# Tree attention as one pipeline over all items: three score half-steps in a ring, one numerator and one denominator bank, normalising on GpSimd

**Profiler page.** How to read it: one execution, slowest core, us unless ns; L and a number is a source line. 1 busy time by engine, 2 the same in 40 slices (tenths; PEclk the granted TensorE clock), 3 DMA queues, 4 the chain that set the end, 5 groups by cost and what they waited for, 6 DMA issues and landing times. The chain is left out here.

```text
span 1963.2 us, 31322 instructions
## 1 busy us (share of the span) xinstructions
PE 1780.8 (91%) x10965; PEld 813.9 (41%) x11006; DVE 1410.8 (72%) x1631; ACT 1033.9 (53%) x1198; POOL 270.0 (14%) x324
## 2 busy tenths in 40 slices
PE   7888599999999999999779999898899699999997
PEld 5666322222222222222245555555554444444443
DVE  3877378788887887788534855765676578888885
ACT  1655377777787777777222222323222256655654
POOL 2220000000000000000012211312211112322223
PEclk9999799999999999999889999999999899999999
DMA  7564464150514314150101101101100201111110
GB/s 245 172 198 130 131 164 92 38 118 11 123 40 88 85 48 93 36 139 15 53 25 47 68 22 46 67 21 46 68 22 0 65 22 43 48 48 43 43 43 33
DMA packets 122134, 139.31 MB, mean 71 GB/s; under 512 B 13131, under 2 KB 86859, under 8 KB 122085
## 3 DMA queue, kind: packets, MB, share of 16 engines
q1 hardware_dynamic: 118245, 126.07, 22.8%
q0 software_dynamic: 3840, 12.59, 2.2%
HBM read 96.68 MB, written 41.94 MB: 71 GB/s over the span
## 5 line engine op out<-in xcount | busy, mean ns | idle before, releaser
L780 ACT ACTIVATE probs<-psum 128x1024 f32<-128x1024 f32 (+3 forms) x640 | 544.0, 895 | 172.9 <-PE psum L730 97.9
L801 DVE TENSOR_TENSOR probs<-probs,probs 128x2048 f32<-128x2048 f32 (+3 forms) x240 | 447.4, 1864 | 139.3 <-ACT probs L780 82.0
L727 PE MATMUL psum<-queryT,keyT 128*128 128x512 f16 (+3 forms) x1280 | 337.0, 352 | 37.8 <-ACT probs L780 21.4
L742 PE MATMUL psum<-probs,value 128*32 128x512 f32 (+3 forms) x2560 | 299.2, 541 | 0.0
L727 PEld LDWEIGHTS psum<-queryT,keyT 128*128 128x128 f16 x1280 | 98.1, 97 | 404.7 <-ACT probs L780 273.5
L1363 PE MATMUL psum<-ternaryT,xqT 128*128 128x512 bf16 x992 | 236.5, 382 | 3.4 <-ACT xqT L1414 1.8
L1216 DVE TENSOR_TENSOR soft<-psum,cap 128x1232 f32<-128x1232 f32 x32 | 46.1, 1440 | 136.8 <-PE psum L1089 135.5
L1363 PEld LDWEIGHTS psum<-ternaryT,xqT 128*128 128x128 bf16 x1024 | 98.1, 99 | 109.2 <-issue 3.0
L393 PE MATMUL psum<-w_vz,xT 128*128 128x296 f32 x512 | 134.0, 415 | 5.9 <-ACT xT L471 5.9
L1126 ACT ACTIVATE softT<-psum 77x2048 f32<-77x2048 f32 x32 | 59.8, 1869 | 140.5 <-PE psum L1093 140.5
L1144 POOL TENSOR_TENSOR rstd<-moments,eps 128x4 f32<-128x4 f32 x16 | 3.2, 200 | 903.4 <-DVE moments L1196 903.4
(11 more groups left out here) (122 smaller groups left out, 2277.6 us busy)
## 6 DMA issues: line engine op xcount, KB each, us to landing
keyT<-feat_d SPq DMA_DIRECT2D x128, 128.0 KB, 3.3
queryT<-feat_d SPq DMA_DIRECT2D x64, 256.0 KB, 4.9
xs<-in_x SPq DMA_DIRECT2D x8, 1024.0 KB, 6.0
v_d<-vs SPq DMA_DIRECT2D x32, 256.0 KB, 6.0
feat_d<-featT SPq DMA_DIRECT2D x8, 1024.0 KB, 4.4
value<-v_d SPq DMA_DIRECT2D x32, 256.0 KB, 5.4
ctxT_d<-ctxT SPq DMA_DIRECT2D x32, 256.0 KB, 2.4
tree_ctxT<-ctxT_d SPq DMA_DIRECT2D x8, 1024.0 KB, 5.2
```

Source lines behind the costliest of these rows:

```text
L727: last = nc.tensor.matmul(psum[:, h, q0:CH], keyT[:, kt // NT, h, (kt % NT) * P:(kt % NT + 1) * P], queryT[:, qc, h, q0:CH], start=True, s ...
L742: last = nc.tensor.matmul(psum[32 * h:32 * h + 32, NUM[qc % 2], q0:CH], value[:, kt // NT, kt % NT, 32 * h:32 * h + 32], p[:, h, q0:CH], s ...
L780: nc.scalar.activation(probs[g % 2][kt % NT][:, 2 * u:2 * u + 2, q0:CH], psum[:, 2 * u:2 * u + 2, q0:CH], ACT.Exp, scale=1.0 / DEPTH).then ...
L801: ins = nc.vector.tensor_tensor(p[0][:, :, q0:CH], p[0][:, :, q0:CH], p[t][:, :, q0:CH], ALU.add)
```

**Timings so far.**

| what | value |
|---|---|
| time, median of 3 runs | 1964.78 us (1964.36 to 1968.24) |
| the profiled execution: span of its trace (no time of its own is recorded beside it) | 1963.2 us |
| first exponential starts / last one starts (of 640) | 248.76 us / 950.43 us |
| ScalarE, line 780 (exponentials), whole span | 544.0 us busy, x640 |
| VectorE, line 801 (sums of probabilities) | 447.4 us busy, x240 |
| VectorE, line 809 (reciprocals) | 107.3 us busy, x32 |
| 300 to 900 us: TensorE clock granted | 1.00 |
| 450 to 900 us: TensorE's weight loads for scores waiting for ScalarE | 175.3 us (266 times) |
| 450 to 900 us: ScalarE idle before an exponential, waiting for scores | 99.0 us (169 times) |

**Reference program.**

```python
paths = sigmoid(x @ Wp + bp).reshape(B, T, H, 5).transpose(0, 2, 1, 3)
pq, pk = paths[:, :, :, None, :], paths[:, :, None, :, :]
agree = pq * pk + (1.0 - pq) * (1.0 - pk)
sim = cumprod(agree, axis=-1).sum(axis=-1) / 5
sim = where(causal_mask, -inf, sim)
attn = softmax(sim, axis=-1)
ctx = einsum('bhqk,bhkd->bhqd', attn, V)      # then @ Wo, residual, layer norm
```

**Patch.** The scores go through a ring of three half-steps (six banks) in place of two halves (four banks), so that a half is written once the half three before has been exponentiated. Numerators and denominators have one bank each in place of two. TensorE's order in a slot becomes both score halves of step n, the weighing of step n-2 and, every fourth slot, the denominators of the group that ended three steps before. ScalarE copies the finished numerators out of PSUM to SBUF; VectorE takes the reciprocal; GpSimd multiplies the two in SBUF. The steps of the next item follow those of this item without a gap in the order of any engine: the loop runs over 7 items, shifted by four steps, and the last item is written out behind it.

```diff
--- before.py
+++ after.py
@@ -648,12 +648,14 @@
         scored = Steps(sem("scored"), 2 * len(STEPS))
         exped = Steps(sem("exped"), 2 * len(STEPS))
         pv_done = Steps(sem("pv_done"), len(STEPS))
+        num_kept = Steps(sem("numerators_kept"), QC)
         summed = Steps(sem("probs_summed"), len(GROUPS))
         den_done = Steps(sem("den_done"), len(GROUPS))
+        inverted = Steps(sem("den_inverted"), QC)
         normed = Steps(sem("ctx_normed"), QC)
         chain = sem("attention_chain")
-        NUM, DEN = (4, 5), (6, 7)
-        LAG, DEN_LAG = 1, 3
+        HALVES, NUM, DEN = 3, 6, 7
+        LAG, DEN_LAG, AHEAD = 2, 3, 4
         psum = core.psum
         block = stack.enter_context(nc.Block())
@@ -664,6 +666,27 @@
         def group_of(n):
             qc, kt = STEPS[n]
             return GROUPS.index((qc, kt // NT))
+        def last_of(qc):
+            return STEPS.index((qc, NT * (qc + 1) - 1))
+        def places(n, u):
+            first_bank = 2 * ((2 * n + u) % HALVES)
+            return psum[:, first_bank:first_bank + 2, :]
+        def run(eng, at):
+            for n in range(AHEAD):
+                at(0, n, False)
+            with eng.Fori(0, ITEMS - 1) as j:
+                for n in range(AHEAD, len(STEPS) + AHEAD):
+                    at(j, n, True)
+            for n in range(AHEAD, len(STEPS) + AHEAD):
+                at(ITEMS - 1, n, False)
         @block.sync
         def _(sp):
@@ -719,15 +742,18 @@
                 qc, kt = STEPS[n]
                 q0 = first(qc, kt)
+                half = 2 * n + u
                 if kt == 0 and u == 0:
                     pe.wait_ge(loaded[qc], (j + 1) * (16 * LOADS))
-                pe.wait_ge(exped.sem, exped.part(j, 2 * n + u - 1))
-                for h in (2 * u, 2 * u + 1):
+                pe.wait_ge(exped.sem, exped.part(j, half - 1 if half < 2 else half - 2))
+                to = places(n, u)
+                for e in range(2):
+                    h = 2 * u + e
                     diagonal = kt >= NT * qc
-                    last = nc.tensor.matmul(psum[:, h, q0:CH], keyT[:, kt // NT, h, (kt % NT) * P:(kt % NT + 1) * P],
+                    last = nc.tensor.matmul(to[:, e, q0:CH], keyT[:, kt // NT, h, (kt % NT) * P:(kt % NT + 1) * P],
                                             queryT[:, qc, h, q0:CH], start=True, stop=not diagonal)
                     if diagonal:
-                        last = nc.tensor.matmul(psum[:, h, q0:q0 + P], core.causal[:], core.identity16[:],
+                        last = nc.tensor.matmul(to[:, e, q0:q0 + P], core.causal[:], core.identity16[:],
                                                 start=False, stop=True)
                 last.then_inc(scored.sem, 1)
@@ -737,86 +763,126 @@
                 p = probs[group_of(n) % 2][kt % NT]
                 pe.wait_ge(exped.sem, exped.part(j, 2 * n + 2))
                 if kt == 0:
-                    pe.wait_ge(normed.sem, normed.part(j, qc - 1))
+                    pe.wait_ge(num_kept.sem, num_kept.part(j, qc))
                 for h in range(4):
-                    last = nc.tensor.matmul(psum[32 * h:32 * h + 32, NUM[qc % 2], q0:CH],
+                    last = nc.tensor.matmul(psum[32 * h:32 * h + 32, NUM, q0:CH],
                                             value[:, kt // NT, kt % NT, 32 * h:32 * h + 32],
                                             p[:, h, q0:CH], start=(kt == 0), stop=(kt == NT * (qc + 1) - 1))
                 last.then_inc(pv_done.sem, 1)
             def denominators(j, g):
                 qc, k = GROUPS[g]
+                if k == 0:
+                    pe.wait_ge(inverted.sem, inverted.part(j, qc))
                 pe.wait_ge(summed.sem, summed.part(j, g + 1))
                 for h in range(4):
-                    last = nc.tensor.matmul(psum[32 * h:32 * h + 32, DEN[qc % 2], :], core.ones[:, 0:32],
+                    last = nc.tensor.matmul(psum[32 * h:32 * h + 32, DEN, :], core.ones[:, 0:32],
                                             probs[g % 2][0][:, h, :], start=(k == 0), stop=(k == qc))
                 last.then_inc(den_done.sem, 1)
-            with pe.Fori(0, ITEMS) as j:
-                for n in range(len(STEPS) + LAG):
-                    if n < len(STEPS):
-                        scores(j, n, 0)
-                    g, late = divmod(n - DEN_LAG, NT)
-                    if late == 0 and 1 <= g < len(GROUPS):
-                        denominators(j, g - 1)
-                    if n < len(STEPS):
-                        scores(j, n, 1)
-                    if n >= LAG:
-                        weigh(j, n - LAG)
-                denominators(j, len(GROUPS) - 1)
+            def at(j, n, more):
+                if n < len(STEPS):
+                    scores(j, n, 0)
+                    scores(j, n, 1)
+                elif more:
+                    scores(j + 1, n - len(STEPS), 0)
+                    scores(j + 1, n - len(STEPS), 1)
+                w = n - LAG
+                if 0 <= w < len(STEPS):
+                    weigh(j, w)
+                elif w >= len(STEPS) and more:
+                    weigh(j + 1, w - len(STEPS))
+                g, late = divmod(n - DEN_LAG - (NT - 1), NT)
+                if late == 0 and 0 <= g < len(GROUPS):
+                    denominators(j, g)
+            run(pe, at)
         @block.scalar
         def _(act):
             exped.start(act)
-            with act.Fori(0, ITEMS) as j:
-                for n, (qc, kt) in enumerate(STEPS):
-                    q0, g = first(qc, kt), group_of(n)
-                    if kt % NT == 0:
-                        act.wait_ge(den_done.sem, den_done.part(j, g - 1))
-                    for u in range(2):
-                        act.wait_ge(scored.sem, scored.part(j, 2 * n + u + 1))
-                        nc.scalar.activation(probs[g % 2][kt % NT][:, 2 * u:2 * u + 2, q0:CH],
-                                             psum[:, 2 * u:2 * u + 2, q0:CH], ACT.Exp,
-                                             scale=1.0 / DEPTH).then_inc(exped.sem, 1)
+            num_kept.start(act)
+            def exps(j, n, u):
+                qc, kt = STEPS[n]
+                q0, g = first(qc, kt), group_of(n)
+                if kt % NT == 0 and u == 0:
+                    act.wait_ge(den_done.sem, den_done.part(j, g - 1))
+                act.wait_ge(scored.sem, scored.part(j, 2 * n + u + 1))
+                nc.scalar.activation(probs[g % 2][kt % NT][:, 2 * u:2 * u + 2, q0:CH], places(n, u)[:, :, q0:CH],
+                                     ACT.Exp, scale=1.0 / DEPTH).then_inc(exped.sem, 1)
+            def keep_numerators(j, qc):
+                act.wait_ge(stored.sem, stored.part(j, qc - 1))
+                act.wait_ge(pv_done.sem, pv_done.part(j, last_of(qc) + 1))
+                nc.scalar.activation(ctxT[qc % 2][:], psum[:, NUM, :], ACT.Copy).then_inc(num_kept.sem, 1)
+            def at(j, n, more):
+                for u in range(2):
+                    if n < len(STEPS):
+                        exps(j, n, u)
+                    elif more:
+                        exps(j + 1, n - len(STEPS), u)
+                    if u == 0:
+                        for qc in range(QC):
+                            if n == last_of(qc) + LAG:
+                                keep_numerators(j, qc)
+            run(act, at)
+        @block.gpsimd
+        def _(pool):
+            normed.start(pool)
+            def normalise(j, qc):
+                pool.wait_ge(num_kept.sem, num_kept.part(j, qc + 1))
+                pool.wait_ge(inverted.sem, inverted.part(j, qc + 1))
+                nc.gpsimd.tensor_tensor(ctxT[qc % 2][:], ctxT[qc % 2][:], inverse[:],
+                                        ALU.mult).then_inc(normed.sem, 1)
+            def at(j, n, more):
+                for qc in range(QC):
+                    if n == last_of(qc) + AHEAD:
+                        normalise(j, qc)
+            run(pool, at)
         @block.vector
         def _(dve):
             summed.start(dve)
-            normed.start(dve)
-            CHAIN = len(GROUPS) * (NT - 2) + QC
-            with dve.Fori(0, ITEMS) as j:
-                own = Chain(dve, chain, CHAIN, j)
-                def sum_group(g):
-                    qc, k = GROUPS[g]
-                    n0 = NT * g
-                    p = probs[g % 2]
+            inverted.start(dve)
+            LINKS = NT - 2
+            def add_tile(j, g, t):
+                qc, k = GROUPS[g]
+                n0 = NT * g
+                p = probs[g % 2]
+                q0 = first(qc, k * NT + t)
+                if t == 1:
                     dve.wait_ge(pv_done.sem, pv_done.part(j, n0 + 1))
-                    for t in range(1, NT):
-                        q0 = first(qc, k * NT + t)
-                        dve.wait_ge(exped.sem, exped.part(j, 2 * (n0 + t) + 2))
```

(36 more changed lines are left out.)

**Outcome.** Change in run time: +0.94%.

The changed kernel took 1985.97 us (median of 4 runs, 1983.76 to 1987.52) against 1965.92 us of the kernel before (4 runs): a ratio of 1.0094, 95% interval 1.0079 to 1.0108, so it is slower by 20 us where 43 us less had been forecast. The profiled execution took 1986.65 us, its trace spans 1984.7 us. Behind the attention nothing moved (864 us after, 863 us before). The attention, from just ahead of its first exponential to its end, takes 725 us in place of 704.

The account below looks back on a forecast made before the run. The prediction took TensorE to bound the attention: 51 us of removable waits, less 8 us left for remaining hindrances, gave 1965 - 43 = 1922 us, between 1903 and 1950 us.

Parts of the forecast that it names:

- TensorE bounds the stage: Tree attention, about 702 us: TensorE's products set the time, 8.8 us a full group without waits, 81 us an item.
- The ceiling: Most that removing TensorE's waits in the attention could gain: 6.4 us for an item, 51 us for eight.
- waits for ScalarE would go: Attention: the third score half gives ScalarE work while TensorE weighs and makes denominators, removing waits; part of the 51 us.
- The feared other way: Score halves ahead of the weighing wait about 0.4 us a step: 7 us more an item, about 2015 us; slower had 0.08.
- the other engines have room: Attention, per item of 81 us: ScalarE busy 68 us plus 2 us for copies, VectorE 69 us.
- a reciprocal stands among the sums: VectorE in the attention: one of three remaining hindrances, sharing an 8 us allowance with two concerning ScalarE.
- 8 us for it and all else: Allowance off the 51 us gain: score half waiting for an exponential, ScalarE's step close to TensorE's, reciprocal among the sums.

**Why the prediction was wrong.**

The main cause: the change made TensorE wait for VectorE ahead of the denominators, 49.9 us in the attention, and up to 18.8 us more went to half clock during and behind such waits, together about 69 us. These ate the roughly 50 us that the change really gained and 20 us more.

- **That TensorE bounds the stage and that its products alone need about 81 us for an item was right.** The forecast built a full group from a weighing (0.99 us), four scores (0.97 us) and denominators (1.00 us) and found at most 51 us to gain, 1914 us. After the change the attention's 725 us less standstill and clock loss leave about 653 us; and with VectorE's reciprocal replaced by a copy, so that VectorE was in time, the kernel took 1912.8 us (one run). The ceiling was sound. How it divides between the third score half, the later weighing and the seam between items wasn't tried.
- **That waits for ScalarE would go was right**: 21.4 us of TensorE's waits became 0.3. The feared other way, that both score halves ahead of the weighing would wait about 0.4 us a step, did not come. (Its own 7 us an item would have made 2021 us, not the 2015 us given.)
- **The step that failed: "the other engines have room", because VectorE is busy for 69 of an item's 81 us.** That is a sum of busy time; what was asked of VectorE is a chain between two points of TensorE's order. The forecast should have counted the slots. A slot is TensorE's work for one step: four scores and a weighing, 1.96 us. Before, a group's first tile was weighed one slot behind its scores, and the group's denominators stood between the two score halves of the seventh slot behind these scores: five slots, a score half and the denominators of the group before lay between, 11.3 us without waits. After, the weighing comes a slot later and the denominators a score half earlier: four slots and a denominator product, 8.8 us. In there VectorE must now do two sums (4.7 us), a reciprocal (3.4 us) and a third sum (2.3 us), 10.4 us, where the reciprocal stood behind the sums before. The lack is 1.6 us and more at three groups of an item: there TensorE waited 1.6 to 2.5 us, 24 times in all, and 0.2 us at six short groups. All these durations stood in the trace before; the slots stood in the diff.
- **The forecast did see that a reciprocal stands among the sums, but took 8 us for it and all else.** It measured about 69 us. It also hadn't looked at what two banks for the denominators had been good for. Before, the reciprocal stood behind the sums of the next group and had a bank to itself. With one bank it must be done before the next chunk's denominators: moved behind the third sum, it left the wait at 50.6 us, merely with the reciprocal as the thing waited for, and the kernel took 1979.7 us.
- **GpSimd isn't free for VectorE.** The multiplication was counted as work that leaves VectorE (32 x 0.69 us). But VectorE's sums rose from 447.4 to 475.6 us, and with GpSimd working on 8 of 512 columns the sums took 443.5 us and the kernel 1969.1 us, 17 us less. In the timeline GpSimd starts while a sum runs (562.18), takes 3.13 us, and two sums take 5.51 us where two others took 4.71 us. The Trainium skill, page "SBUF — State Buffer", section "SBUF: two separate sides", says that of a VectorE operation with two SBUF inputs and a GpSimd operation that reads SBUF, the one that starts first holds the ports they share for its whole instruction, and the other is blocked. The trace agrees: GpSimd's 3.13 us (to 565.31) spans the rest of the sum, which ends at about 564.2, and the next sum is the one that grows. It cost VectorE next to nothing where no sum stood ready: with a copy in place of the reciprocal VectorE paused behind its third sum (for 0.9 us at 555 us of that trace), GpSimd finished in that pause, and the sums took 449.1 us.

What settles it is one number: with the denominators one slot later (and the reciprocal, which follows them, behind the third sum) the otherwise unchanged kernel took 1930.7 us, 0.9822 of the kernel before (0.9805 to 0.9838). The wait for the sums fell to 1.0 us, and the clock stayed at 1.00. Of the 18 us that this lies above the 1912.8 us with the copy, 12 us are TensorE's longer standstill (15.5 against 3.3 us), 7.7 us of it for the reciprocal and the one bank; the rest stays open.

**What to carry to other kernels.**

When a pipeline is regrouped, don't ask whether an off-path engine has enough free time, but count for each of its chains from which instruction it may start to which instruction must have its result, in slots of the bounding engine, before and after. A consumer that moves later on one side (the weighing that frees a tile) and earlier on the other (the denominators) can take a fifth of the chain's time away (11.3 to 8.8 us here) without changing any duration. And a buffer cut from two to one brings a second deadline: ask what had been living in the other one.

**What was not expected of the hardware.**

- Standstills of TensorE of at most 2.5 us were enough, some of the time, to bring its granted clock from 1.00 to 0.50: 11 stretches with 24 waits of 1.6 to 2.5 us, at a cost of up to 18.8 us. With 24 waits of 1.5 to 1.9 us it was 5 stretches, and with waits of at most 1.1 us none. The length alone doesn't decide it: in the profiled execution with the reciprocal behind the third sum, 24 waits of 1.6 to 2.5 us left a single stretch of 3.4 us. Between executions of that kernel this moves the time: 1974 to 1988 us at mean clocks of 0.972 to 0.962.
- GpSimd's multiplication of 128x512 float32 tiles has a mean of 2.7 us in the records, but most of that is standing in line behind a running sum of VectorE: the median is 3.13 us, the shortest took 1.26 us. For 8 columns it was still 1.65 us in the mean, with 0.20 us for the shortest.
- VectorE's reciprocal of a 128x512 float32 tile in PSUM takes 3.35 us, against 0.69 us for a copy of the same tile or a product of one of that size.
